# A mixer, two feed-forward layers and a displacement on one core: the three later stages written as one block, and a new order in the mixer

## What was changed

`ffn`, `displace` and `ffn` become one function `layers` with one block. Its buffers are placed by hand in one arena, and the two layers and the displacement use the same places at different times. The displacement takes images 5, 6, 7, 0, 1, 2, 3, 4; the norm of its first image, its matrices and the mean of its second stand among the last down products of the first layer. The norm of the second layer's first image is run as a ninth image of the displacement. The second layer's weights are loaded at the end of the first; their sums are taken in displacement steps 1 and 2 and their signs in steps 4 and 5. The quantised result of the first layer's last image is finished in displacement step 0. In the mixer POOL takes states 0, 2 and 12 with a lag of 7 instead of 11, 13 and 15 with 8, and the other work stands at other steps. The arithmetic of the mixer is unchanged.

```diff
 GROUP = 4
-POOL_N, POOL_LAG = (11, 13, 15), 8
-
-COPY_Y, TURN_Y_AT, GATED_Y_AT = 4, (22, 38, 48, 71, 81, 0), (28, 43, 52, 73, 91, 5)
+POOL_N, POOL_LAG = (0, 2, 12), 7
+
+COPY_Y, TURN_Y_AT, GATED_Y_AT = 4, (26, 34, 50, 67, 89, 0), (33, 40, 55, 71, 95, 5)
 Y_IN = (BX, BZ, BY, BX, BX, BZ)
-OUT_IN, RES_AT = (BX, BY, BX), (9, 17, 17)
+OUT_IN, RES_AT = (BX, BY, BX), (11, 13, 18)
 LAST_OUT_AT, LAST_OUT_IN = 89, (BX, BY, BZ)
-MEAN_AT, CENTER_AT, SQUARE_AT, VAR_AT, RSTD_AT, SCALE_AT = 14, 19, 23, 16, 25, 27
-GATE_AT, GATE_IN = (15, 18, 35, 48, 65, 66), (BX, BZ, BY, BX, BY, BZ)
-IN_AT, IN_IN = (23, 28, 30, 35, 39, 44), (BY, BZ, BX, BX, BY, BZ)
-CONV_IN_AT, CONV_AT = (33, 35, 38, 42, 46, 51), (33, 36, 38, 44, 46, 51)
-SILU_AT = (28, 41, 54, 79)
+MEAN_AT, CENTER_AT, SQUARE_AT, VAR_AT, RSTD_AT, SCALE_AT = 13, 18, 26, 20, 29, 29
+GATE_AT, GATE_IN = (17, 21, 32, 48, 64, 65), (BX, BZ, BY, BX, BY, BZ)
+IN_AT, IN_IN = (27, 29, 31, 39, 42, 43), (BY, BZ, BX, BX, BY, BZ)
+CONV_IN_AT, CONV_AT = (35, 38, 39, 44, 50, 51), (34, 35, 37, 44, 49, 50)
+SILU_AT = (30, 41, 54, 75)
 SILU_CONV, SILU_GATE = ((), (0, 1, 2), (3, 4, 5), ()), ((0, 1), (2,), (3,), (4, 5))
-XP_AT, XP_COPY_AT = 53, 61
-DT_AT, DT_IN = (58, 59, 60, 64, 6, 9), (BX, BY, BZ, BX, BZ, BZ)
-DT_READ_AT = (63, 65, 69, 71, 11, 15)
-DT_ADD_AT = (78, 79, 84, 94, 20, 23)
+XP_AT, XP_COPY_AT = 48, 60
+DT_AT, DT_IN = (55, 60, 62, 63, 5, 11), (BX, BY, BZ, BX, BZ, BZ)
+DT_READ_AT = (64, 68, 70, 72, 11, 19)
+DT_ADD_AT = (72, 73, 74, 90, 19, 33)
 EARLY = 4
-DT_U_AT = 7
+DT_U_AT = 11
...
+MOVED = tuple(range(FFN_B, B)) + tuple(range(FFN_B))
+SUM_IN, TOTAL_IN, SIGN_IN = (1, 2), 2, (4, 5)
+SETUP_STEPS = 19
...
+        w1 = put("w1", [P, CT, HID], "w1", dt=F32R)
+        w2 = put("w2", [P, MT, DM], "w2", dt=F32R)
+        raw1 = put("raw1", [P, CT, HID], "w1")
+        raw2 = put("raw2", [P, MT, DM], "w2")
+        hid = put("hid", [P, MT, HW], "hid")
+        xc, ta, tb, tc = (hid[:, CT * j:CT * (j + 1)] for j in range(4))
+        xn = put("xn_l", [P, CT, HW], "xn")
+        sq = put("sq", [P, HALVES, CT, T], "sq")
+        rstd = put("rstd_l", [P, HW], "rstd")
+        xres = put("xres_l", [P, CT, HW], "xres")
+        y2 = put("y2", [P, CT, HW], "y2")
+        res = y2
+        xh = (put("xh_0", [P, CT, HW], "shared", 0, F32R), put("xh_1", [P, CT, HW], "shared", 5 * TILE, F32R))
+        xl = (put("xl_0", [P, CT, HW], "shared", 3 * TILE, F32R), put("xl_1", [P, CT, HW], "shared", 8 * TILE, F32R))
+        xsum = (put("xsum_0", [P, HW], "shared", 6 * TILE), put("xsum_1", [P, HW], "shared", 4 * TILE))
+        gl = (put("gl_0", [P, AHEAD, HW], "shared", 7 * TILE, F32R), put("gl_1", [P, AHEAD, HW], "shared", 11 * TILE, F32R))
+        gh = (put("gh_0", [P, AHEAD, HW], "shared", 11 * TILE, F32R), put("gh_1", [P, AHEAD, HW], "shared", 0, F32R))
+        g = put("g", [P, 2, HW], "shared", 15 * TILE)
+        mats = put("mats", [P, NMAT, P], "shared", 0)
+        blocks = put("blocks", [P, NMAT, SIDE], "shared", NMAT * P * 4)
+        work = put("work", [P, NMAT, SIDE], "shared", NMAT * (P + SIDE) * 4)
+        td = put("td", [P, CT, HW], "shared", 11 * TILE)
+        te = put("te", [P, CT, HW], "shared", 14 * TILE)
...
+            def load_d(d):
+                if d == 0:
+                    sp.wait_ge(split_lo, HALVES * FFN_B)
+                else:
+                    sp.wait_ge(centered_d, HALVES * d)
+                if B - FFN_B <= d < B:
+                    sp.wait_ge(stored, 16 * (MOVED[d] + 1))
+                if d == B:
+                    sp.wait_ge(stored_d, 16 * (B - FFN_B + 1))
+                sp.dma_start(xn[:], X[MOVED[d] if d < B else 0]).then_inc(x_in_d, 16)
+
+            def finish_d(d):
+                sp.wait_ge(added_d, CT * (d + 1))
+                sp.dma_start((X if MOVED[d] < FFN_B else OUT)[MOVED[d]], res[:]).then_inc(stored_d, 16)
+                if d < B - 1:
+                    sp.dma_start(xres[:], X[MOVED[d + 1]]).then_inc(xres_in_d, 16)
+                else:
+                    sp.dma_start(xres[:], X[0]).then_inc(xres_loaded, 16)
...
+                        down(f, k)
+                        if f == LAST[0] and k == 1:
+                            mean_of_d(0)
+                        if f == LAST[0] and k == 4:
+                            var_of_d(0)
+                        if f == LAST[0] and k == 8:
+                            mean_of_d(1)
+
+            def mean_of_d(d):
+                pe.wait_ge(x_in_d, 16 * (d + 1))
+                if d == 0:
+                    pe.wait_ge(up_read, UPS)
+                    pe.wait_ge(top_eps[0], FFN_B)
+                else:
+                    pe.wait_ge(ln_read_d, HALVES * d)
+                if d == TOTAL_IN + 2:
+                    pe.wait_ge(summed, 2 * (GROUPS + 1))
+                    mm(ph[0][:, 0:2 * GROUPS], ones[:], wsum[:].rearrange("p j q -> p (j q)"), start=True, stop=True).then_inc(sums_full, 1)
+                    pe.wait_ge(means_done, GROUPS + 3)
+                for h in range(HALVES):
+                    for t in range(CT):
+                        last = mm(ph[h][:], mean_w[:], xn[:, t, half(h)], start=t == 0, stop=t == CT - 1)
+                    last.then_inc(mean_d, 1)
...
+            pe.wait_ge(mats_done, 1)
+            for d in range(B):
+                axis(d, 0, ta, ta_done, x_full)
+                var_of_d(d + 1)
+                axis(d, 1, tc, tc_done, y_full)
+                if d + 2 <= B:
+                    mean_of_d(d + 2)
+
+            pe.wait_ge(signed1, 2 * GROUPS)
+            pe.wait_ge(signed2, 2)
+            for m in range(MT):
+                if m == MEAN_BEFORE:
+                    norm_mean(FIRST[1] + 1)
+                if m == VAR_BEFORE:
+                    norm_var(FIRST[1] + 1)
+                up(FIRST[1], m, True)
...
+                        gelu(f, k)
+                        if f == LAST[0] and k == 6:
+                            for h in range(HALVES):
+                                square_of_d(0, h)
+                        if f == LAST[0] and k == 9:
+                            nc.scalar.preload_act_table_set("natural_log_exp_and_others")
+                            act.wait_ge(tapped, 2)
+                            af(blocks[:], blocks[:], ACT.Exp, scale=-2.0).then_inc(gauss, 1)
+                            rstd_of_d(0)
+                    for m in range(CT):
...
+            for f in range(FFN_B):
+                image(f, f > 0, f < LAST[0], f < LAST[0] - 1)
+
+            nc.scalar.preload_act_table_set("natural_log_exp_and_others")
+            for d in range(B):
+                for t in range(CT):
+                    read_x(d, t)
+                    if t < HALVES:
+                        square_of_d(d + 1, t)
+                rstd_of_d(d + 1)
+                if d == SIGN_IN[0]:
+                    for q in range(GROUPS):
+                        sign1(1, q)
+                if d == SIGN_IN[1]:
+                    sign2(1)
+                for t in range(CT):
+                    read_y(d, t)
+                    if d == B - 1 and t < HALVES:
...
+                gelu_split(f, 4)
+                if meets:
+                    center_of_d(0, 0)
...
+                gelu_split(f, 5)
+                if meets:
+                    center_of_d(0, 1)
...
+                gelu_split(f, 6)
+                if meets:
+                    blocks_part()
...
+                gelu_split(f, 10)
+                if meets:
+                    scale_of_d(0)
...
+                gelu_split(f, 11)
+                if meets:
+                    blocks_rest()
...
+            def blocks_part():
+                dve.wait_ge(up_full, UPS)
+                then(v.tensor_tensor(work[:], over_j(lag[:]), over_o(whole[:]), ALU.add))
+                then(v.tensor_tensor(blocks[:], work[:], over_o(part[:]), ALU.add))
+                v.tensor_tensor(blocks[:], blocks[:], blocks[:], ALU.mult).then_inc(tapped, 1)
+                then(v.tensor_tensor(work[:], work[:], work[:], ALU.mult))
+
+            def blocks_rest():
+                dve.wait_ge(gauss, 2)
+                flat = "p j o -> p (j o)"
+                then(v.scalar_tensor_tensor(blocks[:].rearrange(flat), work[:].rearrange(flat), 4.5, blocks[:].rearrange(flat),
+                                            ALU.is_le, ALU.mult))
+                then(v.tensor_tensor(blocks[:], blocks[:], over_o(scale[:]), ALU.mult))
+                dve.wait_ge(mats_zero, 1)
+                for s in range(SIDES):
+                    rows = slice(s * SIDE, (s + 1) * SIDE)
+                    last = v.tensor_copy(mats[rows, :, s * SIDE:(s + 1) * SIDE], blocks[rows])
+                last.then_inc(mats_done, 1)
...
+            def scale_of_d(d):
+                for h in range(HALVES):
+                    dve.wait_ge(rstd_d, HALVES * d + h + 1)
+                    v.tensor_tensor(xc[:, :, half(h)], xc[:, :, half(h)],
```

(185 more changed lines are left out.)

1183 lines of the change are left out of this document (528 added, 655 removed).

## The program it belongs to

```python
h = dA * h + (dt_t * u_t)[..., None] * B_t[:, None, :]      # _mamba: a step of the scan
y = jnp.einsum('bdn,bn->bd', h, C_t)                        # sum over the 16 states
...
gamma = jnp.max(jnp.abs(ag))                                # _bitlinear: 5 groups over the batch
xq = xq.at[g * gs:(g + 1) * gs].set(jnp.clip(ag * QB / (gamma + EPS), -QB + EPS, QB - EPS))
...
disp = _displace(x.reshape(B, P, cpp, h, w), off_int)       # shift of each group of 8 channels, then
out = lax.conv_general_dilated(disp, kw, ...)               # a 5x5 separable Gaussian, per channel
...
x = x + _L0_conv_ref(_ln_c(x), ...)                         # mixer
t = t + _L0_ffn_ref(_ln_t(t), L0_ffn_W1, ...)               # first feed-forward layer
x = x + _L1_conv_ref(_ln_c(x), L1_conv_offset)              # displacement
t = t + _L1_ffn_ref(_ln_t(t), L1_ffn_W1, ...)               # second feed-forward layer
```

## The kernel as it stood

| what | value |
|---|---|
| median time | 4086.53 us |
| profiled execution, own time | 4086.44 us |
| its span in the profile | 4084.6 us |
| busy, share of the span | PE 79%, DVE 88%, ACT 59%, POOL 65% |
| mean granted PE clock | 0.847 of full speed |

### One profiled run, no edit

One profiled execution on the slowest core, in us unless ns is written; L12 is line 12 of the kernel. 1 busy time (PEld: TensorE's weight loads), 2 busy tenths in 40 slices (PEclk: granted clock), 3 DMA queues, 4 the chain that ended last, 5 costly groups with the idle time before them and its releaser, 6 DMA issues. The chain is left out here.

```text
span 4084.6 us, 46958 instructions
## 1 busy us (share of the span) xinstructions
PE 3228.0 (79%) x12680; PEld 2031.4 (50%) x12680; DVE 3592.1 (88%) x3923; ACT 2425.7 (59%) x4146; POOL 2657.4 (65%) x2125
## 2 busy tenths in 40 slices
PE   5877778787877778787877768787679997958998
PEld 2444444444444444444444444444447774536776
DVE  4999999999999999999999999999947876856786
ACT  4756575576657556665756665675536553646653
POOL 3888988979798888879888897889901100441110
PEclk7888878797888879797878879787689998979999
DMA  3020221202020220202021120202030113451112
GB/s 136 9 106 19 88 73 36 91 17 99 9 106 31 77 81 27 92 17 98 17 99 47 61 92 16 91 17 98 1 101 31 48 63 109 166 189 61 47 48 79
DMA packets 82123, 275.22 MB, mean 67 GB/s; under 512 B 15116, under 2 KB 23820, under 8 KB 65444
## 3 DMA queue, kind: packets, MB, share of 16 engines
q1 hardware_dynamic: 80916, 270.75, 18.3%
q10 hardware_dynamic: 912, 1.10, 0.1%
HBM read 229.88 MB, written 41.95 MB: 67 GB/s over the span
## 5 line engine op out<-in xcount | busy, mean ns | idle before, releaser
L644 POOL TENSOR_TENSOR slot<-dtu,b_rep 128x512 f32<-128x512 f32 x1536 | 1909.7, 1272 | 338.7 <-PE ysum L350 337.5
L350 PE MATMUL ysum<-ident,slot 128*128 128x128 f32 x6144 | 1035.8, 316 | 537.2 <-POOL slot L654 281.9
L535 ACT ACTIVATE state<-dt,aneg 128x512 f32<-128x512 f32 x1536 | 1040.8, 688 | 484.0 <-DVE slot L735 457.0
L350 PEld LDWEIGHTS ysum<-ident,slot 128*128 128x128 f32 x6144 | 821.3, 162 | 985.7 <-POOL slot L654 372.3
L735 DVE TENSOR_TENSOR slot<-state,c_rep 128x512 f32<-128x512 f32 x1248 | 835.8, 670 | 0.0
L727 DVE TENSOR_TENSOR_SCAN state<-state,carry,slot 128x512 f32<-128x512 f32 x624 | 792.6, 1277 | 23.3 <-issue 10.2
L727 DVE TENSOR_TENSOR_SCAN state<-state,slot 128x512 f32<-128x512 f32 x624 | 756.3, 1219 | 50.6 <-ACT state L535 27.0
L654 POOL TENSOR_TENSOR slot<-slot,c_rep 128x512 f32<-128x512 f32 x288 | 365.4, 1269 | 79.8 <-ACT carry L544 47.6
L1092 ACT ACTIVATE hid_f<-ph_f,bias_f 128x512 f32<-128x512 f32 x240 | 164.7, 691 | 198.8 <-PE ph_f L967 197.4
L544 ACT ACTIVATE carry<-state 128x1 f32<-128x1 f32 x624 | 102.2, 164 | 266.7 <-DVE slot L735 266.3
L967 PE MATMUL ph_f<-xh_f,w_f 128*128 128x512 f32 x720 | 215.5, 409 | 29.2 <-DVE xl_f L1224 16.8
(11 more groups left out here) (209 smaller groups left out, 4957.7 us busy)
## 6 DMA issues: line engine op xcount, KB each, us to landing
b_rep<-rows_of_b_and_c SPq DMA_DIRECT2D x64, 1024.0 KB, 4.6
c_rep<-rows_of_b_and_c SPq DMA_DIRECT2D x64, 1024.0 KB, 4.7
result_f<-between_layers SPq DMA_DIRECT2D x10, 1536.0 KB, 9.9
xn<-in_x SPq DMA_DIRECT2D x16, 768.0 KB, 4.4
xres<-in_x SPq DMA_DIRECT2D x16, 768.0 KB, 4.4
between_layers<-xres SPq DMA_DIRECT2D x16, 768.0 KB, 3.5
xn_f<-between_layers SPq DMA_DIRECT2D x8, 1536.0 KB, 6.3
xres_d<-between_layers SPq DMA_DIRECT2D x8, 1536.0 KB, 9.6
```

What stands on the lines that cost most here:

```text
L350: last = mm(ysum[:, cols], slot[:, (NS * k + n) % SLOTS, cols], ident[:], start=n == 0 and j == 0, stop=n == NS - 1, is_transpose=True, sk ...
L535: af(state[:, (NS * k + n) % BANKS], dt[:, k], ACT.Exp, scale=aneg[:, k, n:n + 1]).then_inc(exp_done, 1)
L644: tt(slot[:, q % SLOTS], dtu[:, k % 2], b_rep[:, n], ALU.mult).then_inc(dbu_done, 1)
```

## Forecast, written ahead of the run

DVE was taken to pace the mixer (busy 361 of 376 us), latency alone the stretches between later blocks. Gains 31 + 48 + 5 - 15 + 27 = 96 us from 4086.5 gave 3990 us, range 3945 to 4030.

## Timing with the edit

The edit saved 2.2% of the run time.

The changed kernel takes 3997.03 us, the median of four runs (3992.12 to 4000.06), against 4086.52 us, here the median of four runs as well; the ratio is 0.9781, 95% interval 0.9764 to 0.9798. The prediction was 3990 us. The profiled execution has a span of 3995.3 us, 89.3 us less than before.

The account below looks back on a forecast made before the run.

Parts of the forecast that it names:

- First seam: First layer's last down product to displacement's first scaling, 49 us: norm and matrices go under those products; 18 taken back, gain 31.
- Second seam: Displacement's eighth scaling to second layer's first up product, 78 us: with the norm as ninth image 30 us remain, gain 48.
- The period of one image: In the displacement: one image takes 22.8 us, so the norm as ninth image comes one such period after the eighth.
- The other term: Between displacement and second layer: splitting the ninth image into high and low parts comes some 7 us after its norm.
- The stretch in which the signs had stood among the first up products: Second layer's start: weight signs no longer stand among the first up products, about 5 us gained.
- Given back in the displacement: Weight sums and last quantised image add some 17 us of DVE; first residual waits for store and load; 15 us lost.
- Mixer: DVE's work stays the same, only waits can go: half of the 54 us for ACT's decay, gain 27 us.
- the step: In the mixer: last POOL state 12 closes the sum earlier, ACT waits less, half of DVE's 54 us wait goes.
- The strongest way to the other side: Mixer: POOL's states 0 and 2 delay DVE over 1 us per tile, displacement gains nothing, about 4110 us; slower 0.04.

## Review

### Why the prediction was right

**The sum and its terms.** The forecast was 96 us less, the measurement 89.5 us less (4086.5 to 3997.0), and the main cause is the one named: latency between stages that had each been a block of their own. With the three later stages merged and the mixer left alone the kernel took 4028.0 us instead of 4085.4, 57.4 us less, which is 64% of the whole. The mixer's new constants alone, with the old blocks behind, brought 32.5 us. The forecast added up 31 + 48 + 5 - 15 + 27; in the two traces the same terms are 32.1, 43.5, 4.3, -19.3 and 33.9, with 5.4 us given back in the first layer that had no term. That the total came within 7 us is in part luck: the later stages gave less than forecast, the mixer more, and most of the mixer's gain came another way than forecast.

**First seam, forecast 31 us, measured 32.** From the last down product to the displacement's first product 49.5 us became 1.4, and the last image grew by 15.9 us, against 18 taken for that growth and the bias reads together. The growth is three groups of twelve products of the norm, 5.3 us each. The forecast did not say how much of the gain needs the norm to stand among the products. Little does: with the norm and the matrices behind the products, and a store moved ahead of a load that would have held it up, the kernel took 4006.3 us, 9.3 more than the changed one. The rest, some 23 us, is what the meeting of the engines, the fresh loads, the set-up and the store of the last result had cost together; no run separates them.

**Second seam, forecast 48 us, measured 43.5.** From the scaling of the eighth image to the first up product 78.3 us became 34.8, not 30. The period of one image was near (forecast 22.8 us, measured 23.4). The other term, scaling and split into high and low parts, was forecast at 7 us and took 11.4: 6.9 for the two scaling instructions and 4.4 for the first of the two DVE instructions of the split, which is all that the first product needs. In the changed kernel these two took 8.24 us, against 3.41 us in the first layer, where POOL does nothing beside them; here POOL was adding the residual and then summing tiles.

```profile
2986.67 3.41 DVE L1506 TENSOR_TENSOR xl<-xn_l,xh 128x1536 fp32r<-128x1536 f32 x2
...
3595.97 8.24 DVE L1506 TENSOR_TENSOR xl<-hid,xh 128x1536 fp32r<-128x1536 f32 x2
```

The stretch in which the signs had stood among the first up products, forecast 5 us shorter, got 4.3 us shorter. That the signs are the reason was not tried. Of the second seam itself there are only the two traces: no run tells the ninth image, the early loads of the weights and the missing meeting apart.

**Given back in the displacement, forecast 15 us, measured 19.3.** From the first product to the eighth scaling 154.5 us became 173.8. The forecast counted DVE's added work. PE's waits from 3392 to 3600 us show that it acts through order as well:

```profile
PE ph_l L1156 <- DVE wsum_l L1634: 13.8, 1, 13.8
PE ph_l L1160 <- DMA xn_l<-between_layers: 6.9, 1, 6.9
```

The mean of one image stands in PE's program behind the total of the weight sums, and the period in which it does so took 37.4 us instead of 23.4. And the load of the fourth image was issued at 3424.1, behind the store of the last quantised result at 3423.1, in the same queue, though its buffer had been free since 3416.9; that period took 28.5 us instead of 23.5. Each of the two periods has 5.1 us of weight sums on DVE in it as well, so what the order alone costs is not shown.

**Not in the sum: 5 us.** The first layer's stretch up to its first image's last up product took 4.1 us longer and its later images 1.3. About half of the 4.1 us comes with the mixer: with its new constants and the old blocks the stretch took 80.1 us, with the old mixer and the merged block 80.4, where it was 78.2 before. In the merged block DVE makes the taps of the displacement there, and its busy time in the stretch is 46.4 us instead of 42.1; that this is what costs the other half was not tried.

**Mixer, forecast 27 us, measured 32.5: the size was near, the step failed.** The step was that ACT would wait less for the sum over 16 states, so that half of the 54 us in which DVE waits for ACT's decay would go. Its first half holds: ACT's wait for the sum fell from 201.9 to 85.7 us, POOL's from 337.5 to 125.0. Its second half does not: ahead of the scans, ACT's part went only from 58.2 to 47.3 us. With POOL's states and lag alone changed, ACT's wait for the sum fell to 143.6 us and DVE's wait for ACT's decay rose from 58 to 70. The other 20 us or so came from waits that the forecast had not looked at: the residual's wait for PE (16.4 to 1.2 us) and a wait for POOL's slots that comes six times (20.3 to 10.2 us; three of the six carry no name in the profile of the kernel before), less 5 us that the gated products wait longer for PE, 4.2 of them in the mixer's tail, where the last gated product waits 14.79 us instead of 10.58. Nor do POOL's states do it alone. With states 0, 2, 12, lag 7 and the old steps the kernel took 4068.0 us, 17 less; with the new steps and the old states 4085.6, no change; with both 4052.8, 32.5 less. Some 15 us belong to the two together. Which of the new steps work with the new states was not tried, nor the lag apart from the states.

**The strongest way to the other side**, that states 0 and 2 would hold the sum at the start of every tile and make DVE wait over 1 us per tile for POOL's slots, did not come: in the mixer DVE waited for POOL 31.7 us after and, with the unnamed waits, 43.5 before, of which 21.5 and 23.2 are the single first wait of the launch. Its 4110 us is also no sum of what it names: 96 tiles of 1 us with no gain behind them are 4182 us, and only with the forecast's 69 us of the later stages taken off does one come near 4110.

### What to carry to other kernels

Between two stages that meet, count everything from the last product of one to the first product of the next: here 49 and 78 us. At the first of them the merged block without weaving kept some 23 of the 32 us gained, and weaving the next stage's norm into the last products brought only the other 7 to 9. A queue of transfers takes its waits in the order of the program: a store that frees a buffer must stand ahead of a load that waits for later work, or it waits with it, which cost 20 us here. Constants that place work at steps belong to the assignment of engines they were laid out for; judge them together, as neither half here showed what both bring.

### What the runs showed of the hardware

DVE's instructions with both inputs in SBUF took about twice as long beside POOL's residual addition, and that addition took longer too. In the kernel before, the scaling of two halves took 3.42 us while POOL was idle (at 3447.7 us) and 6.78 us while POOL added a residual (at 3607.0); in the changed kernel 3.38 to 3.43 and 6.88 to 6.91. POOL's three additions took 11.60 us beside the scaling and 8.44 without it. The transposes, with one input, took 1.25 us beside POOL.

```profile
3604.93 11.60 POOL L1768 TENSOR_TENSOR res_d<-te_d,xres_d 128x1024 f32<-128x1024 f32 x3 [11.66 <-DVE te_d L1683]
...
3645.64 8.44 POOL L1768 TENSOR_TENSOR res_d<-te_d,xres_d 128x1024 f32<-128x1024 f32 x3 [10.38 <-DMA xres_d<-between_layers]
```

The mixer, where POOL is busy most of the time, does not show it: DVE's product with C has one input in PSUM (`state`) and took 0.67 us beside POOL (at 2955.8) and without (at 2959.3). The Trainium skill, page SBUF — State Buffer, section SBUF: two separate sides, says that a DVE instruction with two inputs in SBUF and a GpSimd instruction that reads SBUF take turns on a shared pair of ports, and that the later one is blocked; the trace agrees in which instructions are slowed, though no run here shows which engine held the pair. It adds 3.4 us of DVE's time to the scaling of six of the displacement's eight images before, and to that of six of nine after, and the merged block newly puts the split of the second layer's first image under it. How much of it reaches the kernel's time was not tried.

With the mixer's new steps the executions spread more. The kernel before stayed within 4084 to 4087 us on one chip, with the new steps and the old states it took 4081 to 4091 there, and its mean granted clock was 0.84 instead of 0.848. Why was not followed.
